# Turned weights and attended values moved to the start of each unit of a windowed attention pipeline

**Trace summary.** The page is one execution under the profiler, slowest core; times in us unless marked ns, Lnnn a source line. Parts: engine busy times, 40 slices in busy tenths (PEclk is TensorE's granted clock), DMA queues, the critical chain, the costliest instruction groups (busy, mean ns, idle before and its releaser), DMA issues.

```text
span 2188.2 us, 59188 instructions
## 1 busy us (share of the span) xinstructions
PE 1910.8 (87%) x24176; PEld 1225.0 (56%) x24176; DVE 1665.5 (76%) x2554; ACT 1288.0 (59%) x2167; POOL 1142.6 (52%) x1012
## 2 busy tenths in 40 slices
PE   5327799999999999999998999999999999788987
PEld 2113566666566666666665666656666666425554
DVE  4776777778777777778777777778778787358998
ACT  3133566766666666676666666766667666462222
POOL 3001665576555765557655577555675565102443
PEclk8658999999999999999999999999999999999999
DMA  3000454334534345333444444444434443110000
GB/s 118 0 0 10 111 136 101 94 91 108 136 97 99 97 109 134 96 94 96 115 126 99 103 102 99 111 119 106 99 97 108 108 98 93 42 45 1 1 1 20
DMA packets 110935, 187.11 MB, mean 86 GB/s; under 512 B 25678, under 2 KB 43724, under 8 KB 109772
## 3 DMA queue, kind: packets, MB, share of 16 engines
q1 hardware_dynamic: 110668, 183.32, 33.3%
HBM read 21.76 MB, written 1.05 MB: 10 GB/s over the span
## 4 chain that ended last, share of the span: by engine, by line
PE 53%; ACT 17%; DVE 16%; issue 7%; DMA 4%; SPq 2%; POOL 0%; DVEq 0%; ACTq 0%; POOLq 0%
PE bank L523 9%; PE bank L534 7%; PE bank L467 6%; PE bank L494 6%; ACT arena L851 4%; DMA arena<-xres 3%; PE bank L702 3%; DVE arena L1202 3%; PE bank L444 3%; PE bank L442 3%; PE bank L443 3%; ACT arena L845 2%; ACT arena L826 2%; PE bank L498 2%; DVE arena L1371 2%
## 5 line engine op out<-in xcount | busy, mean ns | idle before, releaser
L1202 DVE SCALAR_TENSOR_TENSOR arena<-bank,arena 128x512 f32<-128x512 f32 x768 | 515.9, 734 | 1.5 <-ACT arena L827 1.0
L1438 POOL TENSOR_TENSOR arena<-arena 128x512 f32<-128x512 f32 x192 | 243.7, 1269 | 453.4 <-ACT arena L827 453.4
L1448 POOL TENSOR_TENSOR arena<-arena 128x512 f32<-128x512 f32 x192 | 246.3, 1283 | 285.2 <-DVE arena L1202 285.2
L857 ACT ACTIVATE arena<-bank 128x512 f32<-128x512 f32 x192 | 114.6, 597 | 351.1 <-PE bank L523 351.1
L1216 DVE TENSOR_REDUCE arena<-bank 128x8 f32<-128x512 f32 x192 | 132.1, 688 | 242.4 <-PE bank L498 242.4
L523 PEld LDWEIGHTS bank<-arena 128*64 128x64 f32 x6144 | 196.9, 139 | 200.1 <-ACT arena L851 120.9
L523 PE MATMUL bank<-arena 128*64 128x64 f32 x6144 | 223.6, 226 | 52.2 <-ACT arena L851 52.2
L494 PEld LDWEIGHTS bank<-arena 128*32 128x32 f32 x12288 | 180.3, 110 | 145.8 <-issue 144.9
L1449 POOL TENSOR_TENSOR arena<-arena 128x512 f32<-128x512 f32 x192 | 257.0, 1339 | 0.0
L1210 DVE SCALAR_TENSOR_TENSOR arena<-bank,arena 128x1024 f32<-128x1024 f32 x192 | 233.5, 1216 | 16.5 <-POOL arena L1449 11.2
L1453 POOL TENSOR_TENSOR arena<-arena 128x512 f32<-128x512 f32 x192 | 200.2, 1043 | 63.8 <-DVE arena L1226 63.8
(11 more groups left out here) (242 smaller groups left out, 3703.6 us busy)
## 6 DMA issues: line engine op xcount, KB each, us to landing
arena<-arena SPq DMA_DIRECT2D x384, 128.0 KB
arena<-arena SPq DMA_DIRECT2D x768, 64.0 KB
arena<-arena SPq DMA_DIRECT2D x96, 384.0 KB, 3.5
arena<-in_wqkv SPq DMA_DIRECT2D x6, 1536.0 KB, 8.5
arena<-arena SPq DMA_DIRECT2D x96, 96.0 KB, 3.6
arena<-in_wo SPq DMA_DIRECT2D x6, 512.0 KB, 5.2
xraw<-xres SPq DMA_DIRECT2D x24, 128.0 KB, 3.2
arena<-xres SPq DMA_DIRECT2D x24, 128.0 KB, 3.2
```

What stands on the lines that cost most here:

```text
L1202: ins = dve.scalar_tensor_tensor(t4[:, o, :], bank[a][:, :], lp[:, pi // GROUPS // B, gain:gain + 1], rot_s[:, at_ + t, :], ALU.mult, ALU. ...
L1438: pool.tensor_tensor(sqs[:, i % 2, :], sqb[:, i % 2, 0, :], sqb[:, i % 2, 1, :], ALU.add).then_inc(p["sqadd"], 1)
L1448: pool.tensor_tensor(dst[:, 0, :], t4[:, 0, :], t4[:, 1, :], ALU.subtract)
```

**Starting point.**

| what | value |
|---|---|
| median time | 2192.32 us |
| profiled execution | 2190.08 us, span 2188.2 us |
| TensorE busy | 1910.8 us (87%) |
| VectorE, ScalarE, GpSimd busy | 1665.5, 1288.0, 1142.6 us |
| TensorE busy from 300 to 1800 us | 1404.61 of 1500 us, granted clock 1.00 |
| mask matmul behind the scores (L498) | 0.39 us |
| one matmul of row work (L534 and like it), two passes | 0.86 us, start to start |
| scores of one unit to those eight units on (L494, 999.81 and 1069.05 us) | 69.24 us |
| VectorE reciprocal (L1226) | 0.20 us |
| ScalarE table load (L871, L877) | 1.28 us each |

**Reference program.**

```python
for i in range(6):
    x = attn_layer(shift_tokens(x), Wqkv[i], q_scale[i], k_scale[i], Wo[i]) + x
    x = ffn_layer(shift_tokens(x), ln_g[i], ln_b[i], W1[i], b1[i], W2[i], b2[i]) + x

def attn_layer(x, Wqkv, qs, ksc, Wo):
    q, k, v = split(x @ Wqkv)                 # per head
    q, k = l2norm(q) * qs, l2norm(k) * ksc
    q, k = rotary(q, scale), rotary(k, 1 / scale)
    sim = einsum(q, k of two windows) * 8     # masked
    return (softmax(sim) @ v of two windows) @ Wo

def ffn_layer(x, g, bln, W1, b1, W2, b2):
    a, gate = split(layernorm(x) @ W1 + b1)
    return a * gelu(gate) @ W2 + b2
```

**Patch.** TensorE now begins a unit with `turn(un - 1)`, then the scores of `un`, then `attend(un - 1)`, and only then projection, values, row work and norms. `mean` and `spread` of the row work move behind the norms, where the third gate already was. ScalarE copies the turned weights first, takes the squares behind the exponential and the copy of the attended values, and does its row work last; the three gelus move from the sixth unit of a row to the end of the fifth. On GpSimd `normalise` moves ahead of the addition of squares. The third gate's result moves from bank 4 to bank 7, the first two `up` results trade banks, and waits follow.

```diff
--- before.py
+++ after.py
@@ -466,13 +466,11 @@
                 need(pe, p["scale_dve"], i)
                 pe.matmul(bank[2][:, :], blocks_s[:, :], sqs[:, i % 2, :], start=True, stop=True).then_inc(p["n2_mm"], 1)
 
-            def values(pi, c, gates):
-
+            def values(pi, c):
                 n, g = pi // GROUPS, pi % GROUPS
                 if c == 0:
                     need(pe, p["split"], piece(n // B, g, V))
                 need(pe, p["v_out"], 2 * pi + c)
-                need(pe, p["gelu_act"], 3 * gates)
                 for j in range(2):
                     t0 = WIN + 128 * (2 * c + j)
                     mm = three(bank[4][:, j * GD:(j + 1) * GD],
@@ -528,7 +526,7 @@
             def project_out(m, ks):
                 if ks[0] == 0:
                     need(pe, wo_in, 16 * (m // B + 1))
-                    need(pe, p["hh_dve"], 3 * m - 1)
+                    need(pe, p["hh_dve"], 3 * m - 2)
                 need(pe, p["o_out"], UNITS * m + 2 * (ks[-1] // 2) + 2)
                 for k in ks:
                     mm = pe.matmul(bank[3][:, :], wo_s[:, k, :], ot[:, k, :], start=(k == 0), stop=(k == 7))
@@ -554,17 +552,17 @@
                 if j == 1:
                     need(pe, p["fln_act"], m + 1)
                 if j == 2:
-                    need(pe, p["v_out"], min(2 * (GROUPS * (m + 1) + 3) + 2, 2 * NG))
-                pe.matmul(bank[(7, 3, 4)[j]][0:fn, :], w1_s[:, FF + f0:FF + f0 + fn], xh, start=True, stop=True) \
+                    need(pe, p["gelu_act"], 3 * m + 1)
+                pe.matmul(bank[(7, 3, 7)[j]][0:fn, :], w1_s[:, FF + f0:FF + f0 + fn], xh, start=True, stop=True) \
                     .then_inc(p["fg_mm"], 1)
 
             def up(m, j):
                 f0, fn = FT[j]
                 if j < 2:
-                    need(pe, p["gelu_act"], 3 * m + j + 1)
+                    need(pe, p["gelu_act"], 3 * m + j + 2)
                 else:
-                    need(pe, p["hh_dve"], 3 * m + 1)
-                pe.matmul(bank[(7, 3, 7)[j]][0:fn, :], w1_s[:, f0:f0 + fn], xh, start=True, stop=True) \
+                    need(pe, p["hh_dve"], 3 * m + 2)
+                pe.matmul(bank[(3, 7, 7)[j]][0:fn, :], w1_s[:, f0:f0 + fn], xh, start=True, stop=True) \
                     .then_inc(p["fa_mm"], 1)
 
             def down(m):
@@ -590,10 +588,6 @@
                     project_out(m, (2, 3, 4))
                 if u == 1:
                     project_out(m, (5, 6, 7))
-                if u == 2:
-                    mean(m)
-                if u == 3:
-                    spread(m)
                 if u == 5:
                     gate(m, 0)
                     gate(m, 1)
@@ -601,24 +595,31 @@
                     up(m, 0)
                     up(m, 1)
 
+            def late_row_work(m, u):
+                if u == 2:
+                    mean(m)
+                if u == 3:
+                    spread(m)
+                if u == 5:
+                    gate(m, 2)
             need(pe, z["cm_done"], B)
             for un in range(FIRST, LAST):
                 n, u, i, pi = un // UNITS, un % UNITS, un + 4, un // 2
+                if 0 <= un - 1 < NU:
+                    turn(un - 1)
                 if 0 <= un < NU:
                     scores(un)
+                if 0 <= un - 1 < NU:
+                    attend(un - 1)
                 if 0 <= i < 2 * NG:
                     project(i)
                 if 0 <= pi + 1 < NG:
-                    values(pi + 1, un % 2, min(max(n - (u < 6), 0), ROWS))
-                if 0 <= un - 1 < NU:
-                    turn(un - 1)
+                    values(pi + 1, un % 2)
                 row_work(n, u)
-                if 0 <= un - 1 < NU:
-                    attend(un - 1)
                 if 0 <= i < 2 * NG:
                     norms(i)
-                if u == 5 and 0 <= n - 1 < ROWS:
-                    gate(n - 1, 2)
+                if 0 <= n - 1 < ROWS:
+                    late_row_work(n - 1, u)
 
 
             pe.wait_ge(z["fin_sum"], B)
@@ -872,7 +873,7 @@
                 for j, (f0, fn) in enumerate(FT):
                     need(act, p["fg_mm"], 3 * m + j + 1)
                     need(act, p["hh_dve"], 3 * m)
-                    act.activation(gg[0:fn, j, :], bank[(7, 3, 4)[j]][0:fn, :], ACT.Gelu,
+                    act.activation(gg[0:fn, j, :], bank[(7, 3, 7)[j]][0:fn, :], ACT.Gelu,
                                    bias=lp[0:fn, m // B, L_B1G + j:L_B1G + j + 1]).then_inc(p["gelu_act"], 1)
                 act.preload_act_table_set("natural_log_exp_and_others")
 
@@ -886,23 +887,23 @@
                     centred_square(m)
                 if u == 4:
                     row_rstd(m)
-                if u == 6:
-                    gelu(m)
-
             for un in range(FIRST, LAST):
                 n, u, i, pi = un // UNITS, un % UNITS, un + 4, un // 2
+                if 0 <= un - 1 < NU:
+                    turned_out(un - 1)
                 if 0 <= i - 1 < 2 * NG:
                     rnorm(i - 1)
-                row_work(n, u)
-                if 0 <= i < 2 * NG:
-                    squares(i)
                 if 0 <= un < NU:
                     exponent(un)
                 if 0 <= un - 1 < NU:
-                    turned_out(un - 1)
                     heads_out(un - 1)
+                if 0 <= i < 2 * NG:
+                    squares(i)
                 if 0 <= pi + 1 < NG:
                     values_out(pi + 1, un % 2)
+                row_work(n, u)
+                if u == 5 and 0 <= n - 1 < ROWS:
+                    gelu(n - 1)
 
 
             act.preload_act_table_set("natural_log_exp_and_others")
@@ -1255,7 +1256,7 @@
                 need(dve, p["gelu_act"], 3 * m + j + 1)
                 need(dve, p["fa_mm"], 3 * m + j + 1)
                 need(dve, p["fy_mm"], m)
-                dve.scalar_tensor_tensor(hh[0:fn, j, :], bank[(7, 3, 7)[j]][0:fn, :],
+                dve.scalar_tensor_tensor(hh[0:fn, j, :], bank[(3, 7, 7)[j]][0:fn, :],
                                          lp[0:fn, m // B, L_B1A + j:L_B1A + j + 1], gg[0:fn, j, :],
                                          ALU.add, ALU.mult).then_inc(p["hh_dve"], 1)
 
@@ -1503,10 +1504,10 @@
                 n, u, i = un // UNITS, un % UNITS, un + 4
                 if u == 2 and 0 <= n + 1 < ROWS:
                     tokens_lo(n + 1)
+                if 0 <= un < NU:
+                    normalise(un)
                 if 0 <= i < 2 * NG:
                     square_sum(i)
-                if 0 <= un < NU:
-                    normalise(un)
                 if 0 <= i < 2 * NG:
                     rotate(i)
                 next_weights(n, u)
```

**Estimate beforehand.** The bound was a chain through one whole unit, 8.9 us: a row 8 x 8.9 + 3 x 0.86 + 1.7 = 75.5 us against 69.2, 150 us more over 24 rows, so 2342, stated as 2335; range 2245 to 2395 us.

**Effect.** The kernel now needs 8.5% more time.

The changed kernel took 2383.43 us (median of 6 runs, 2369.77 to 2385.2) against 2194.65 us of the kernel before on the same chip: ratio 1.0851, 95% interval 1.0829 to 1.0873. It is 189 us slower.

The account below looks back on a forecast made before the run.

Parts of the forecast that it names:

- The mechanism: In each unit, GpSimd normalises before adding squares, so TensorE's norms end a chain through the whole unit, at least 8.76 us.
- The length of the chain: From turn through scores, softmax and added squares to norms, a unit takes at least 8.76 us, 8.9 with hand-overs.
- Late row work no longer fills a wait: Mean, spread and third gate, behind the norms on TensorE, add 0.86 us each instead of filling a wait.
- Gelus and the normalised row: Table loads and gelu ahead of ScalarE's copies, about 0.9 us; VectorE's row normalisation into a maximum, about 0.8; 1.7 a row.
- the hand-overs: Passing work between operations of a unit's chain raises its 8.76 us to 8.9; some may be shorter than counted.
- What the change was to win: TensorE's idle time from 300 to 1800 us, about 95 us, mostly ahead of the attended values, which the change removes.
- The step that failed: TensorE in the layer loop: operation times came from the old profile, with no term for a slower clock.

**Why the prediction was right.**

The forecast was 2335 us in a range of 2245 to 2395, slower with a chance of 0.84. The kernel took 2383.43 us against 2194.65, inside the range but 12 us under its upper end: 189 us were lost where 143 were forecast. The mechanism was right and one cost was missing. That the sum came this near is in part luck, since errors of both signs, told below, make up for one another.

**The main cause: the norms now end a chain through the softmax of the same unit, and the work that could fill their wait stands behind them.** Normalising the softmax weights was put ahead of adding the two halves of squares, and TensorE's norms, the last regular matmul of each unit, need the added squares. So the norms, and through TensorE's program order the next unit, stand behind scores, maximum, subtraction, scale, sums, reciprocal and normalise of the same unit. With the squares added first and mean and spread ahead of the norms again, the kernel took 2242.12 us: 141 of the 189 us are these two edits. With the squares put first alone it took 2297.0 us, with mean and spread put back alone 2299.15. So neither is the larger: in a kernel without the other, GpSimd's order costs 57 us and the late row work 55, and some 29 more come only where both are there. That GpSimd's order is enough by itself the kernel before shows: with that swap alone it went from 2189.85 to 2323.74 us, by 134, in a chain that is longer there by a wait of 0.48 us for the exponential. That the late row work costs time even with the squares first has a reason in the trace: ScalarE now takes the squares behind the exponential, so that the norms still wait 1.80 us, at the end of a chain of 8.11 us (8.97 less the 0.86 behind the norms). The prediction named the late row work and GpSimd's order, and left out this second way through ScalarE; no run put it back alone.

**The length of the chain was right.** The prediction summed the durations of the old profile to 8.76 us, 8.9 with hand-overs, and said that no unit could be shorter. Measured in the changed kernel, at full clock: 9.59 us for the units of mean and spread, 0.86 of it behind the norms, so 8.73 for the chain. In the fullest units three matmuls of row work fill the wait and end just when the squares come (8.74 us against 8.61 before). So the loss is not where TensorE had most to do, but where it had least: 1.32 and 1.88 us in the units of mean and spread, against 0.13 in a full one.

**Late row work no longer fills a wait: right.** The prediction added 0.86 us each for mean, spread and third gate. With mean and spread put back ahead of the norms, these units took 8.74 us, 0.85 less each. That makes 41 of the 84 us by which the kernel got faster; most of the rest went with the clock, which then fell 4 times behind the first row instead of 24. The third gate stood behind the norms before the change too, so its 0.86 us belong in the length of a row but are not new.

**Gelus and the normalised row: too small, and made up for by the hand-overs.** The prediction charged 1.7 us a row for the table loads and gelus ahead of ScalarE's copies and for VectorE's row normalisation ahead of a maximum. In the unit of the gates and the one behind it, what lies above the chain of 8.73 and the late gate's 0.86 is 1.01 and 1.55 us (10.60 and 10.28 us measured), 2.6 together. The chain of 8.73 was 0.17 us a unit shorter than the 8.9 charged, 1.4 a row. So a row came to 75.02 us at full clock where 75.5 was forecast.

**What the change was to win was small: right, with one misreading.** The prediction called most of the 95 us of idle time from 300 to 1800 us a wait of the attended values, which the change would remove. The trace of the kernel before gives that wait 38.7 us and the mean's wait for a DMA 37.6. With GpSimd's order and the place of mean and spread restored, but turn and attended values left at the head, the attended values still waited 31.3 us in that stretch: now once a row, where gelus and table loads stand ahead of the copy of the turned weights. The full units took 8.61 us, the same as before, and the kernel 2242.12, which is 52 us slower than the kernel before. By the trace that is mostly ScalarE's new order (spread waits for the centred square, 0.91 us a row; in the unit of the gates the squares wait for a late exponential, 0.92 us a row) and the first row (11.4 us). These were not undone one by one. That the order at the head wins anything in this kernel, no run showed.

**The step that failed is the clock.** The prediction charged each wait with its own length and took matmuls at full speed. But behind waits of 2.4 us and more in units with little other work (and of 1.8 us where the squares were added first), though not behind every one, the granted clock fell from 2.4 to 1.2 GHz for a short stretch, in which a mean takes 1.91 us instead of 1.02. With two matmuls added to such units inside the wait, their results unused, the waits were 0.7 us, the clock stayed up, and the kernel took 2316.38 us: 67 of the 189 us were half clock. In the loops of the profiled executions it was 48 us of 176. The Trainium skill, in "TensorE: Matmul & The Clock Gate", section "HAM oscillation — how this bites in real kernels", describes the same pattern for waits on DMA of about 3 to 5 us: TensorE idles once in each turn of a loop, and its clock gate slows what comes next. The trace agrees on the pattern and differs in the size: here waits of 1.8 and 2.4 us, on another engine, did it too, and not in every turn, since 11 of the 23 rows behind the first kept their clock. In the kernel before, each of the three stretches at half clock in the loop follows a wait of 1.9 to 2.6 us for a DMA ahead of the mean. Against the clock stood errors of the other sign. The prediction took a row from 69.2 to 75.5 us, 150 us over 24 rows. But late DMAs ahead of the mean made the rows of the kernel before 70.0 us on average, and the new row was 75.02, so that at full clock the loop lost 127 us (1782.2 with the added matmuls, less 1655.0 before). These 127 us and 48 of half clock are the 176 us between the profiled loops. Of the medians, 122 us (2316.38 less 2194.61 before on that chip) and 67 of half clock are the 189 us.

**What to carry to other kernels.**

In a loop in which every engine issues in program order, follow for each moved operation what now stands behind it on its own engine: here two lines of an engine that is busy half of the time closed a chain of ten operations over three engines. Look on every engine, since a second chain, here ScalarE's, can hold the same instruction when the first is undone. Sum the chain, compare it with the unit of least work and not with the mean, and put loose matmuls inside the wait, not behind it. Then look at the granted clock wherever a wait of a microsecond or two comes back in each turn: if it falls, the wait costs more than its length, and moving useful work into it pays twice (41 us of mean and spread, put into the wait, gave back 84).

**What was not expected of the hardware.**

Matmuls that only fill a wait made the kernel faster: 2316.38 us with 112 of them, against 2383.43 without. Two stretches at half clock, of 3.4 us each, make a row 3.3 us longer (78.3 instead of 75.0). The same unit with the same wait lost its clock in some rows and kept it in others: with the squares added first, the units of mean and spread took 8.97 and 8.98 us in one row and 10.62 and 10.68 in the next, behind the same waits of 1.8 us. What decides between the two no run shows. In the first row of the kernel before, TensorE waited 1.6 us in each of six units, and its clock stayed up.
